# Cross attention's queries and first keys, loaded inside the block that splits the keys

## The diff under test

`qs` (and `qt`) and the ring `ks` are allocated before the split block where the change needs it. In all four layers SyncE issues the loads of the queries inside the split block, once the two query items have been stored. In layers 2 and 3 SyncE also issues, after the stores of the later items, the first five (layer 2) or four (layer 3) heads of keys, which belong to the first half of the features; and GpSimd writes the rows of ones in that block. In layer 2 all 16 late tiles of values then lie between the first score tiles. Layers 0 and 1 load keys and write ones as before.

```diff
-def split_columns(core, jobs, values):
+def split_columns(core, jobs, values, queries, keys, rows):
...
             @block.gpsimd
             def _(pool):
-                values.ones(pool)
+                chain = Chain(pool, core.counter("pool_chain"))
+                chain(values.ones(pool))
+                keys.ones(nc.gpsimd, rows)
...
             @block.sync
             def _(sp):
+                landed = lambda i: stored[i % RING].reached(16 * PARTS * (i // RING + 1))
+                half = DT + (len(items) - DT) // DT
                 for i, (_, store, j, width, _) in enumerate(items):
                     sp.wait_ge(*rest.reached(i + 1))
                     for k in range(PARTS):
                         sp.dma_start(store(k, j), part[:, k, i % RING, 0:width]).then_inc(*stored[i % RING].step(16))
+                    if i == DT + 1:
+                        for q in range(DT):
+                            sp.wait_ge(*landed(q))
+                        queries.fetch(sp)
+                    if i == half + 1:
+                        for k in range(half - RING, half):
+                            sp.wait_ge(*landed(k))
+                    if i > half and keys.fetched < keys.ring:
+                        keys.fetch(sp)
                 for c in stored:
                     sp.wait_ge(c.sem, c.count)
+                sp.wait_ge(*queries.all_in())
...
-def exponentials(core, oT, qs, qd, kd, values, scale):
+def exponentials(core, oT, qs, keys, values, scale):
...
-    waiting, rest = values.early + WAITING, LATE - WAITING
+    here = keys.fetched > 0
+    waiting = values.early + (0 if here else WAITING)
+    rest = ST - waiting
...
-                for h in range(NH):
-                    if h == 1:
-                        sp.wait_ge(*queries_in.reached(16 * SLOTS))
+                for h in range(keys.fetched, NH):
                     if h >= RING:
                         sp.wait_ge(*shifted.reached((h - RING + 1) * GROUPS))
-                    stack_keys(sp, ks[:, h % RING, :], kd, h, stack_in[h % RING])
+                    keys.fetch(sp)
...
-                pe.wait_ge(*queries_in.reached(16 * SLOTS))
...
-                stack_queries(act, qs, qd, queries_in)
...
-                nc.gpsimd.memset(ks[STACK:STACK + ROWS_M, :, :], 1.0).then_inc(*ones_in.step())
-                pool.wait_ge(*ones_in.reached(1))
+                if not here:
+                    keys.ones(nc.gpsimd, ROWS_M).then_inc(*ones_in.step())
+                    pool.wait_ge(*ones_in.reached(1))
...
@@ norm_and_split (layers 0 and 1)
+                    if i == 2 * DT - 1:
+                        for q in range(DT):
+                            sp.wait_ge(*stored[q].reached(16 * PARTS))
+                        queries.fetch(sp)
...
@@ largest (layer 3)
-                    pe.wait_ge(*queries_in.reached(16 * SLOTS))
-                    pe.wait_ge(*ones_in.reached(1))
...
-                    stack_queries(act, qs, qd, queries_in)
-                    stack_queries(act, qt, qd, again_in)
...
-                    nc.gpsimd.memset(ks[STACK:STACK + ROWS_T, :, :], 1.0).then_inc(*ones_in.step())
-                    pool.wait_ge(*ones_in.reached(1))
```

More of the change, by code:

```diff
@@ L1393, with __init__, fetch, of @@
 STACK_DMAS = 3
+class Keys:
+    def __init__(self, core, ks, kd, ring):
+        self.ks, self.kd, self.ring, self.fetched = ks, kd, ring, 0
+        self.landed = [core.counter(f"stack_in{i}") for i in range(ring)]
+        self.since = [c.count for c in self.landed]
+    def fetch(self, sp):
+        h = self.fetched
+        stack_keys(sp, self.of(h), self.kd, h, self.landed[h % self.ring])
+        self.fetched += 1
+    def of(self, h):
+        return self.ks[:, h % self.ring, :]
+    def arrived(self, h):
+        return self.landed[h % self.ring].reached(16 * STACK_DMAS * (h // self.ring + 1), since=self.since[h % self.ring])
+    def ones(self, pool, rows):
+        return pool.memset(self.ks[STACK:STACK + rows, :, :], 1.0)
+class Queries:
+    def __init__(self, core, qd, copies):
+        self.qd, self.copies, self.landed = qd, copies, core.counter("queries_in")
+    def fetch(self, sp):
+        for qs in self.copies:
+            stack_queries(sp, qs, self.qd, self.landed)
+    def all_in(self):
+        return self.landed.sem, self.landed.count
 def start_context(core, sp, src):
@@ L1491 @@
 LATE = 16
+RING = 5
+LARGEST_RING = 4
 class Values:
@@ L1520, in ones @@
         for cut in ones_of(self.vp):
-            self.core.nc.gpsimd.memset(cut, 1.0)
+            last = self.core.nc.gpsimd.memset(cut, 1.0)
+        return last
     def share(self, i, n):
@@ L1543, in exponentials @@
     STEPS = NH * GROUPS
-    RING = 5
     AFTER = 4
     LEAD = PER_HEAD + AFTER + 2
-    stack_in = [core.counter(f"stack_in{i}") for i in range(RING)]
     shifted, weighed, mixed, scored, topped, best, parted, turned, placed, out_, ones_in = (core.counter(x) for x in (
         "shifted", "weighed", "mixed", "scored", "topped", "best", "parted", "turned", "placed", "put", "ones_in"))
-    queries_in = core.counter("queries_in")
-    waiting, rest = values.early + WAITING, LATE - WAITING
+    here = keys.fetched > 0
+    waiting = values.early + (0 if here else WAITING)
+    rest = ST - waiting
     with core.scratch() as sb:
-        ks = sb("ks", [STACK + ROWS_M, RING, S], BF16)
         pT = sb("pT", [P, 2, QUAD * T])
@@ L1572, in rows @@
                     if r % PER_HEAD == 0:
-                        pe.wait_ge(*stack_in[h % RING].reached(16 * STACK_DMAS * (h // RING + 1)))
+                        pe.wait_ge(*keys.arrived(h))
                     if r >= 2:
@@ L1576, in rows @@
                     nc.tensor.matmul(core.bank[4 + r % 2], qs[0:STACK, h, t * P:(t + 1) * P],
-                                     ks[0:STACK, h % RING, c * BANK:(c + 1) * BANK], start=True, stop=True).then_inc(*scored.step())
+                                     keys.of(h)[0:STACK, c * BANK:(c + 1) * BANK], start=True, stop=True).then_inc(*scored.step())
                 def turn(h):
@@ L1590, in shift @@
                     if i == 0:
-                        pe.wait_ge(*ones_in.reached(1))
+                        if not here:
+                            pe.wait_ge(*ones_in.reached(1))
                         pe.wait_ge(*values.kept.reached(ST, since=values.since[1]))
@@ L1599, in shift @@
                         last = nc.tensor.matmul(core.bank[2 * (i % 2) + u // 2][:, (u % 2) * T:(u % 2 + 1) * T],
-                                                ks[:, h % RING, k * P:(k + 1) * P], qs[:, h, :], start=True, stop=True)
+                                                keys.of(h)[:, k * P:(k + 1) * P], qs[:, h, :], start=True, stop=True)
                     last.then_inc(*shifted.step())
@@ L1770, in cross, with biased_heads @@
         values = Values(core, vp, w["v"], LATE)
-        heads(core, store_k, store_q, w, values)
+        qs = sb("qs", [STACK + ROWS_M, NH, T], BF16)
         with core.scratch() as sb2:
-            qs = sb2("qs", [STACK + ROWS_M, NH, T], BF16)
-            attention(core, oT, qs, qd, kd, values, scale)
+            copies = [qs[0:STACK]]
+            if attention is largest:
+                qt = sb2("qt", [STACK + ROWS_T, NH, T], BF16)
+                copies.append(qt[0:STACK])
+            queries = Queries(core, qd, copies)
+            rows, ring = (ROWS_T, LARGEST_RING) if attention is largest else (ROWS_M, RING)
+            if heads is biased_heads:
+                keys = Keys(core, sb2("ks", [STACK + rows, ring, S], BF16), kd, ring)
+                heads(core, store_k, store_q, w, values, queries, keys, rows)
+            else:
+                heads(core, store_k, store_q, w, values, queries, None, rows)
+                keys = Keys(core, sb2("ks", [STACK + rows, ring, S], BF16), kd, ring)
+            if attention is largest:
+                redo = largest(core, oT, qs, qt, keys, values, scale)
+            else:
+                exponentials(core, oT, qs, keys, values, scale)
+        if attention is largest:
+            largest_in_rounds(core, oT, qs, kd, vp, scale, redo)
         finish(core, oT, w["o"], w.get("bo"), w.get("bv"))
-def biased_heads(core, store_k, store_q, w, values):
+def biased_heads(core, store_k, store_q, w, values, queries, keys, rows):
     cuts = S // BANK
     split_columns(core, [(project_columns(core, w["q"], core.xnT, T), lambda j, i: store_q(j, i), DT, T, w["bq"]),
-                         (project_columns(core, w["k"], core.ctxT, BANK), store_k, DT * cuts, BANK, w["bk"])], values)
+                         (project_columns(core, w["k"], core.ctxT, BANK), store_k, DT * cuts, BANK, w["bk"])], values, queries, keys, rows)
 def layer2_cross(core, w):
@@ L1790, in layer3_cross, with norm_and_split @@
     cross(core, w, biased_heads, 1.0 / float(HD) ** 0.5, largest)
-def norm_and_split(core, w, values, eps, store_k, store_q, rotation=None, gain=None):
```

(39 more changed lines are left out.)

## What the kernel has to compute

```python
q = (queries @ Wq + bq).reshape(B, L, 16, 16).transpose(0, 2, 1, 3)     # L = 256
k = (keys @ Wk + bk).reshape(B, S, 16, 16).transpose(0, 2, 1, 3)        # S = 4096
v = (values @ Wv + bv).reshape(B, S, 16, 16).transpose(0, 2, 1, 3)
weights = jax.nn.softmax(jnp.einsum('bhld,bhsd->bhls', q, k) * SCALE, axis=-1)
out = jnp.einsum('bhls,bhsd->bhld', weights, v)  # then joined, @ Wo + bo
```

## Baseline

| what | value |
|---|---|
| median of 3 runs | 2254.4 us (2252.29 to 2259.97) |
| profiled execution's own time | 2255.71 us |
| span of the profile | 2253.9 us |
| busy TensorE, VectorE, ScalarE, GpSimd | 80%, 59%, 45%, 12% |
| mean granted clock of TensorE | 0.877 of full |

### Its profile

How to read it: one execution, slowest core, us unless ns; L and a number is a source line. 1 busy time by engine, 2 the same in 40 slices (tenths; PEclk the granted TensorE clock), 3 DMA queues, 4 the chain that set the end, 5 groups by cost and what they waited for, 6 DMA issues and landing times. The chain is left out here.

```text
span 2253.9 us, 32704 instructions
## 1 busy us (share of the span) xinstructions
PE 1799.3 (80%) x11884; PEld 1057.6 (47%) x11884; DVE 1324.1 (59%) x3420; ACT 1005.4 (45%) x1539; POOL 265.9 (12%) x506
## 2 busy tenths in 40 slices
PE   4559998947499995399989998457689999956499
PEld 3444443536344444378754443224344444424288
DVE  4958884649478863222248885142478888727400
ACT  1436664505456661011245665121347777734232
POOL 2640000003500000000021000000212122200000
PEclk9879998769789995599999999578899999967599
DMA  4163220010533201414254220603621222000332
GB/s 126 55 142 61 60 43 20 1 36 29 131 74 69 57 1 47 166 50 152 70 143 92 61 57 1 229 19 108 147 57 30 43 43 43 1 3 1 113 112 80
DMA packets 97652, 156.38 MB, mean 69 GB/s; under 512 B 19669, under 2 KB 80937, under 8 KB 90860
## 3 DMA queue, kind: packets, MB, share of 16 engines
q1 hardware_dynamic: 96523, 150.28, 24.9%
q10 hardware_dynamic: 960, 3.93, 1.2%
HBM read 127.18 MB, written 27.00 MB: 68 GB/s over the span
## 5 line engine op out<-in xcount | busy, mean ns | idle before, releaser
L2353 DVE MAX8 I-17053cand<-psum 128x8 f32<-128x128 f32 x1024 | 232.4, 287 | 64.7 <-PE psum L2185 60.9
L1674 DVE TENSOR_REDUCE I-6512pm<-psum 128x1 f32<-128x512 f32 x256 | 172.6, 690 | 53.0 <-PE psum L1576 49.5
L1674 DVE TENSOR_REDUCE I-1128pm<-psum 128x1 f32<-128x512 f32 x256 | 172.3, 690 | 46.5 <-PE psum L1576 43.4
L1674 DVE TENSOR_REDUCE I-12258pm<-psum 128x1 f32<-128x512 f32 x256 | 172.2, 690 | 42.0 <-PE psum L1576 39.0
L1509 PE MATMUL psum<-area,ctxT 128*128 128x256 f32 x512 | 146.4, 424 | 36.2 <-PEq L98 35.2
L2269 ACT ACTIVATE I-17051penalty<-psum 128x1024 bf16<-128x1024 f32 x128 | 131.0, 1023 | 72.0 <-PE psum L2206 71.3
L1649 ACT ACTIVATE I-1126pT<-psum 128x1024 f32<-128x1024 f32 x128 | 130.9, 1023 | 62.7 <-PE psum L1599 62.2
L1649 ACT ACTIVATE I-6510pT<-psum 128x1024 f32<-128x1024 f32 x128 | 130.9, 1023 | 62.7 <-PE psum L1599 62.2
L1649 ACT ACTIVATE I-12256pT<-psum 128x1024 f32<-128x1024 f32 x128 | 130.9, 1023 | 62.7 <-PE psum L1599 62.2
L1509 PEld LDWEIGHTS psum<-area,ctxT 128*128 128x128 f32 x512 | 110.4, 218 | 69.7 <-issue 51.5
L2276 ACT ACTIVATE I-17052p<-psum 128x1024 f32<-128x1024 f32 x128 | 130.4, 1019 | 2.2 <-PE psum L2223 1.9
(11 more groups left out here) (649 smaller groups left out, 3320.4 us busy)
## 6 DMA issues: line engine op xcount, KB each, us to landing
I-15649up_w<-in_L_ffn_w SPq DMA_DIRECT2D x8, 1024.0 KB, 12.3
I-15650down_w<-in_L_ffn_w SPq DMA_DIRECT2D x8, 1024.0 KB, 12.1
I-30026up_w<-in_L_ffn_w SPq DMA_DIRECT2D x8, 1024.0 KB, 4.9
I-30027down_w<-in_L_ffn_w SPq DMA_DIRECT2D x8, 1024.0 KB, 7.5
I-10719up_w<-in_L_ffn_w1T SPq DMA_DIRECT2D x8, 896.0 KB, 4.8
I-10720gated_w<-in_L_ffn_w3T SPq DMA_DIRECT2D x8, 896.0 KB, 7.6
I-10721down_w<-in_L_ffn_w2T SPq DMA_DIRECT2D x8, 896.0 KB, 9.5
key_parts<-I-264part SPq DMA_DIRECT2D x48, 128.0 KB
```

What stands on the lines that cost most here:

```text
L1674: nc.vector.tensor_reduce(pm[:, h % 2, t, c:c + 1], core.bank[4 + r % 2], AX.X, ALU.max).then_inc(*topped.step())
L2353: last = nc.vector.max(ranks[:, c * IN_TILE + u, :], sets[:, u])
```

## Expected

The prediction took what ends last at the border from split block to attention block, where nothing overlaps, to decide. From 2254.4 us, gains of 13.8 + 7 + 4.5 = 25 and a price of 6 gave about 2235 us (2226 to 2245).

## Timing with the edit

The edit cost 0.88% of the run time.

The kernel became slower: 2275.24 us (2271.68 to 2280.09, 4 runs) against 2255.11 us (2252.29 to 2259.97, 4 runs), a ratio of 1.0088 with a 95% interval of 1.0063 to 1.0114. That is 20.1 us more, and outside the predicted range. The execution that was profiled after the change took 2280.09 us, with a span of 2278.2 us.

The account below looks back on a forecast made before the run.

Parts of the forecast that it names:

- the memset costs nothing in the split block: Split block of layers 2 and 3: GpSimd, with nearly nothing to do there, takes the memset of the ones; no cost counted.
- the price of the loads of keys: End of the split blocks of layers 2 and 3: keys share the queue with stores; 2 to 9 us later, 6 taken.
- a price for the loads of the queries: Split blocks, all layers: the queries' loads move in; the forecast gave this no separate cost.
- layer 3's start: Start of layer 3's attention block: first scores no longer wait for the memset of the ones; 13.8 us less.
- layer 2's start: Start of layer 2's attention: ten value tiles move between score tiles, about half hidden in VectorE's waits; about 7 us less.
- layers 0 and 1: Attention blocks of these layers: only the queries move, and two waits for them fall away; together 4.5 us less.
- The rival: Split blocks, layers 2 and 3: key loads at 147 GB/s delay later stores 27 and 21 us; about 2277 us; slower: 0.04.

## Afterwards

### Why the prediction was wrong

**The main cause of the 20 us.** The change brought two new costs into the split blocks of layers 2 and 3, and together they outweigh what it gained at the start of the attention blocks. GpSimd's memset of the ones held VectorE's first cast for 15.30 us in layer 2 and 11.89 us in layer 3, so that the first stores came 26.2 us later. From there to their ends the blocks took another 25.4 us more, chiefly for the loads of keys issued among the stores: these cost 27.6 us by themselves, the loads of queries about 4 us in layer 3, and about 6 us of the hold were made good. The gains were 31.5 us. With the cast replaced by a two-input instruction alone the kernel took 2256.0 us, with the loads of keys alone put back into the attention block 2258.4 us, and with both 2238.2 us, against 2275.2 us as changed and 2255 to 2256 us before.

**Wrong: that the memset costs nothing in the split block, where GpSimd has nearly nothing to do.** This is the step that failed first. The prediction asked only whether GpSimd was free, not what VectorE did meanwhile; the term was put at nothing and measured 26.2 us in the two layers. A cast from float32 to bfloat16 in SBUF, 0.29 us by itself, waited for the whole rest of a 17.16 us memset. In the attention block of layers 0 to 2 the memset had run beside VectorE's reductions out of PSUM, and there these took their usual 0.69 us; in layer 3 VectorE was idle beside it. So the profile before showed no sign of the hold. That the form of the instruction decides is shown: a two-input instruction with the same source and destination took 0.42 us within the memset, and the kernel gained 19 us by it. No run put the memset alone back into the attention block. The Trainium skill, page "SBUF — State Buffer", section "Who interferes with whom", says that VectorE's copies and casts can enter a mode that uses a port pair shared with GpSimd, that whoever issues first keeps the pair for its whole instruction, and that `tensor_tensor` has no such mode, though with both inputs in SBUF it contends with a GpSimd instruction that reads SBUF. The traces agree with the first three: 15.30 and 11.89 us for the cast, 0.42 us for the two-input form beside a memset, which reads no tile.

**Wrong by its size: the price of the loads of keys, taken as 6 us and at most 9.** The mechanism, stores that end the block later because keys share the queue, was right. The term measured 15.2 us in layer 2 and 12.4 us in layer 3 once the cast was no longer held, 27.6 us in the place of 6. It had the DMA engines fully busy, at 245 to 286 GB/s, from the first item that shares the queue to the end of the block. (That item is the tenth of the keys and not the eleventh; the 2.75 MB of stores are right.) The rate at full load was a fair estimate: with the cast replaced, layer 2's stretch from that item's stores to the block's end moved 209 GB/s at 76% busy, by an estimate 275 GB/s if fully busy. But the engines did not stay full. In the changed kernel loads and stores together moved 235 GB/s at 88% busy, and the last 7.7 us, with everything issued, 144 GB/s at 42% busy. So the stretch took 35.1 us (1137.7 to 1172.8), where the sum had 23 to 27.

What ends the block is not the bytes but the last stores, and they stood behind the loads. With the cast replaced the last store was issued 56.5 us after the first query store with the loads among the stores and 45.4 us without them, which is 11.0 of the 15.2 us; the issue of the fifteen loads took SyncE 9.2 us. From that last issue to the block's end it was 7.9 us and not 3.7, the other 4.2 us. With the same heads issued behind the last store the first scores of layer 2 came 54.6 us after the first query store and not 64.4. One head among the stores cost 2.5 and 3.6 us. The Trainium skill, page "DMA: Bandwidth & Descriptors", section "Queues, rings and completion order", says that each DMA engine takes up the descriptors of a ring in their order. The 9.7 and 8.6 us that the change of order gave back agree with that, but do not prove it, as SyncE's own order accounts for most of them.

**Left out: a price for the loads of the queries.** The prediction moved them into the split block at no cost. In layer 3, with two sets of queries, the block was 4.3 us longer than in the kernel before even with the cast replaced and no key loaded early; ScalarE waited 8.6 us for stores to land there and not at all before. This is read from the trace and not isolated by a run.

**Right: layer 3's start.** The wait for the memset, put at 13.8 us, went: the stretch from the start of attention to the first distances fell by 14.3 us.

**Right: layer 2's start.** Put at 7 us, with half of ten value tiles hidden, it measured 7.2 us: the 12.2 us before the first scores went, and the way from there to the first exponentials' scores grew from 16.8 to 21.7 us.

**Right in kind, too small: layers 0 and 1.** The two waits for queries were put at 4.5 us; the stretches to the first exponentials' scores fell by 3.5 and 6.5 us. In layer 1 TensorE had stood idle for 2.63 us before its first scores, and ran at the lower of its two clock levels after that (granted clock 0.50 from 616 to 620 us of the span): a value tile between the scores took 1.91 us, against 1.03 us after the change, where no wait comes before and the granted clock is 1.00 from 614 to 630 us. The rows, two of the kernel before and one of the changed one:

```profile
615.79 0.87 PE L1576 MATMUL psum<-I-6509ks,I-6508qs 96*128 96x512 bf16 x2 [2.63 <-DMA I-6508qs<-query_parts]
...
618.02 1.91 PE L1509 MATMUL psum<-area,ctxT 128*128 128x256 f32 x4
```

```profile
614.72 1.03 PE L1562 MATMUL psum<-area,ctxT 128*128 128x256 f32 x4
```

The windows show it too (columns: window, its length, busy us and count of TensorE, its weight loads, VectorE, ScalarE, GpSimd, then granted clock, busy share of the DMA engines, GB/s), first before and then after the change:

```profile
600.00:640.00 40.00, 31.21 (x99) 18.33 (x99) 16.03 (x27) 8.29 (x19) 17.93 (x5) 0.71 0.69 126
```

```profile
600.00:640.00 40.00, 33.78 (x177) 20.31 (x177) 22.62 (x38) 13.81 (x24) 18.69 (x9) 0.91 0.55 100
```

The mean granted clock (the third number from the end) rose from 0.71 to 0.91 there. That the wait brought the lower clock is read from these two traces alone.

**The rival was close in its number and not in its reason.** The prediction named a way to 2277 us: stores held back by the loads of keys for 27 and 21 us. The time came out near it by luck: the loads cost 15.2 and 12.4 us, and the held cast, which the rival did not have, made up the rest.

Two more things stay open. Why the DMA engines were only 42% busy while the last stores landed was not tried. Whether a memset cut into short pieces would let the cast in between was not tried either.

### What to carry to other kernels

Before moving work to an idle engine, look at what runs beside it there: a long GpSimd memset costs nothing beside reductions out of PSUM and 15 us beside one cast in SBUF. When loads are moved ahead of a block's end, ask which transfer ends that block, and do not put the loads in front of it: with the cast replaced, four or five heads among the stores took 1.000 of the time of the kernel before, one head 0.991, all behind the last store 0.993, and none loaded early 0.991. So here the early loads of keys brought no gain clear of noise in any of the three ways; most of what the change can give came from the rest of it. And when a change has two costs, take them away one at a time and together; their four times show whether the costs add up or hide each other.

### What had not been expected of the hardware

SyncE's own issue slows when transfers pile up: a store of keys took 0.57 us to issue in the kernel before, every one of layer 2's 48, and up to 2.44 us in layer 2 and 3.30 us in layer 3 of the changed kernel, with a median still at 0.57 us. A wait of 2.63 us on TensorE in layer 1 cost more than itself: the stretch around it shortened by 6.5 us when it was gone.
